# Row variance on GpSimd, roots in place, earlier key loads, and experts taken in pairs

### What is the reference?

```python
x = x + layernorm(attention(layernorm(x)))
x = x + layernorm(soft_moe(layernorm(x)))

# attention: 16 heads of 16; q, k turned by rotary angles
# heads 0-5: softmax; 6-9: hyperbolic distance; 10-15: q, k of unit length
tq = sqrt(1/curv + sum(q*q)); tk = sqrt(1/curv + sum(k*k))     # hyperbolic heads
qn = q / max(norm(q), 1e-12); kn = k / max(norm(k), 1e-12)     # cosine heads
...
# soft_moe: 16 experts with 16 slots each, hidden width 64
logits   = einsum('bnd,des->bnes', x_unit * scale, mu_unit)
dispatch = softmax(logits, axis=1)                   # over the rows
combine  = softmax(logits over all 256 slots)
slot_in  = einsum('bnd,bnes->besd', xn, dispatch)
h        = gelu(einsum('besd,edh->besh', slot_in, w1) + b1)
slot_out = einsum('besh,ehd->besd', h, w2) + b2
out      = einsum('besd,bnes->bnd', slot_out, combine)
```

### Which lines change?

In the projection, the five operations that turn row statistics into a variance leave VectorE; GpSimd does them in six, after its third and fourth remainders of a step. VectorE keeps the statistics themselves, and its reciprocal of the root moves to the beginning of the next step. ScalarE writes the roots of the hyperbolic lengths straight into the tile that is then scaled in place, without a copy. From step 7 on, two key loads are issued a step where it was one. In the experts stage, two experts share a product: the hidden layer of a pair fills 128 partitions, GELU is applied to the two diagonal blocks of a tile that is zero elsewhere, and the second product has the hidden tile as the standing operand and the weights moving, so that slots come out as rows and the four transposes behind it go. ScalarE copies the first rows of the next batch before the last deviation and the lengths' root instead of after them.

```diff
 NGRP = B * NT // U
-FAC = 11
+FAC = 10
+GVAR = 6
...
                     if m >= NT // U + 3:
-                        for g, i in early_k[:1]:
+                        for g, i in early_k[:2]:
                             load_keys(sp, k, d, 0, g, first_at[g], i)
...
                             load_queries(sp, k, d, 0, g, half, i)
-                        early_k, early_q = early_k[1:], early_q[4:]
+                        early_k, early_q = early_k[2:], early_q[4:]
                 for g, i in early_k:
...
+                def variance(m):
+
+                    x, s = stats[m % 2], st[m % 2]
+                    pool.wait_ge(bs_done, (m + 1) * U)
+                    if m >= 2:
+                        pool.wait_ge(xn_ready, (m - 1) * U)
+                    pick = x[:, :, :].rearrange("p n s -> p s n")
+                    g.tensor_tensor(s[:, 1, :], pick[:, 1, :], pick[:, 4, :], ALU.subtract).then_inc(var_ready, 1)
+                    g.tensor_tensor(s[:, 2, :], pick[:, 2, :], pick[:, 5, :], ALU.add).then_inc(var_ready, 1)
+                    g.tensor_tensor(s[:, 0, :], pick[:, 1, :], pick[:, 4, :], ALU.add).then_inc(var_ready, 1)
+                    pool.wait_ge(var_ready, m * GVAR + 3)
+                    g.tensor_tensor(s[:, 4, :], s[:, 1, :], s[:, 1, :], ALU.mult).then_inc(var_ready, 1)
+                    pool.wait_ge(var_ready, m * GVAR + 4)
+                    g.tensor_scalar(s[:, 4, :], s[:, 4, :], C / 4.0, None, ALU.mult).then_inc(var_ready, 1)
+                    pool.wait_ge(var_ready, m * GVAR + 5)
+                    g.tensor_tensor(s[:, 3, :], s[:, 4, :], s[:, 2, :], ALU.add).then_inc(var_ready, 1)
+
...
+                variance(0)
+                variance(1)
                 for m in range(NGRP + 1):
...
                         rest(old + 3)
+                    if m + 2 < NGRP:
+                        variance(m + 2)
                     if m < NGRP:
...
-                def variance(m):
-                    x, s = stats[m % 2], st[m % 2]
+                def row_stats(m):
+                    x = stats[m % 2]
+                    if m >= 2:
+                        dve.wait_ge(var_ready, (m - 1) * GVAR)
                     dve.wait_ge(x_loaded[m % 3], (m // 3 + 1) * 16)
...
                         v.bn_stats(x[:, u, :], X[:, m % 3, u, :]).then_inc(bs_done, 1)
-                    dve.wait_ge(bs_done, (m + 1) * U)
-                    if m >= 2:
-                        dve.wait_ge(xn_ready, (m - 1) * U)
-                    pick = x[:, :, :].rearrange("p n s -> p s n")
-                    v.tensor_tensor(s[:, 0, :], pick[:, 1, :], pick[:, 4, :], ALU.add).then_inc(var_ready, 1)
-                    v.tensor_tensor(s[:, 1, :], pick[:, 1, :], pick[:, 4, :], ALU.subtract).then_inc(var_ready, 1)
-                    v.tensor_tensor(s[:, 2, :], pick[:, 2, :], pick[:, 5, :], ALU.add).then_inc(var_ready, 1)
-                    dve.wait_ge(var_ready, m * VAR + 3)
-                    v.tensor_tensor(s[:, 4, :], s[:, 1, :], s[:, 1, :], ALU.mult).then_inc(var_ready, 1)
-                    dve.wait_ge(var_ready, m * VAR + 4)
-                    v.scalar_tensor_tensor(out=s[:, 3, :], in0=s[:, 4, :], scalar=C / 4.0, in1=s[:, 2, :],
-                                           op0=ALU.mult, op1=ALU.add).then_inc(var_ready, 1)
...
                     v.tensor_scalar(RN[:, :, :, :], RN[:, :, :, :], 1e-12, None, ALU.max).then_inc(fac_step, 1)
-                    v.tensor_copy(AU[:, :, 0, :], HT[:, :, 0, :]).then_inc(fac_step, 1)
-                    v.tensor_tensor(AU[:, :, 1, :], HT[:, :, 1, :],
+                    v.tensor_tensor(AU[:, :, 1, :], AU[:, :, 1, :],
                                     k["curv"][:, :].unsqueeze(1).to_broadcast([P, U, N_HYP]),
...
                     left = AR[:, :, :, :].rearrange("p n q h -> p n (q h)")
-                    dve.wait_ge(fac_step, n + 5)
+                    dve.wait_ge(fac_step, n + 4)
                     if m:
...
                     v.tensor_copy(AP3[:, :, :, 0], aug).then_inc(fac_step, 1)
+                    dve.wait_ge(fac_step, n + 5)
+                    v.tensor_scalar(F[:, :, 0, 6:12], F[:, :, 0, 6:12], HD ** 0.5, None, ALU.mult).then_inc(fac_step, 1)
                     dve.wait_ge(fac_step, n + 6)
-                    v.tensor_scalar(F[:, :, 0, 6:12], F[:, :, 0, 6:12], HD ** 0.5, None, ALU.mult).then_inc(fac_step, 1)
-                    dve.wait_ge(fac_step, n + 7)
                     v.tensor_tensor(left, aug, AP3[:, :, :, 0], ALU.subtract).then_inc(fac_step, 1)
+                    dve.wait_ge(fac_step, n + 8)
+                    v.tensor_copy(AP3[:, :, :, 1], left).then_inc(fac_step, 1)
                     dve.wait_ge(fac_step, n + 9)
-                    v.tensor_copy(AP3[:, :, :, 1], left).then_inc(fac_step, 1)
-                    dve.wait_ge(fac_step, n + 10)
                     v.tensor_tensor(AP3[:, :, :, 2], left, AP3[:, :, :, 1], ALU.subtract).then_inc(fac_step, 1)
...
                     m, u = group_of(i)
-                    dve.wait_ge(fac_step, m * FAC + 8)
+                    dve.wait_ge(fac_step, m * FAC + 7)
                     dve.wait_ge(qk_ready, i + 1)
...
-                variance(0)
+                row_stats(0)
+                row_stats(1)
                 normal(0)
-                variance(1)
                 normal(1)
...
                         lengths(m - 1)
+                    if mid and m + 1 < NGRP:
+                        normal(m + 1)
                     if m < NGRP:
...
                     if m + 2 < NGRP:
-                        variance(m + 2)
+                        row_stats(m + 2)
                     if mid:
...
                         evacuate(out + 2)
-                    if m + 2 < NGRP:
-                        normal(m + 2)
                     if mid:
...
                 def deviation(m):
-                    act.wait_ge(var_ready, (m + 1) * VAR)
+                    act.wait_ge(var_ready, (m + 1) * GVAR)
                     a.activation(st[m % 2][:, 4, :], st[m % 2][:, 3, :], ACT.Sqrt, bias=k["eps_ln"][:, :],
...
                     a.activation(RN[:, :, :, :], N2[:, :, 0:6].rearrange("p (n q) h -> p n q h", q=2), ACT.Sqrt)
-                    a.activation(HT[:, :, :, :], HN[:, :, :, :], ACT.Sqrt).then_inc(roots_ready, 1)
+                    a.activation(AU[:, :, :, :], HN[:, :, :, :], ACT.Sqrt).then_inc(roots_ready, 1)
...
                         evacuate(out + 2)
-                    if m + 2 < NGRP:
-                        deviation(m + 2)
                     if m + 1 < NGRP:
...
                         squares(now + 3)
+                    if m + 2 < NGRP:
+                        deviation(m + 2)
                     if m >= 2:
...
         w1 = sb("w1", [P, 2, E, HID])
-        b1T = sb("b1T", [HID, E])
-        w2 = sb("w2", [HID, E, C])
+        b1T = sb("b1T", [P, E])
+        b1p = sb("b1p", [P, E // 2])
+        w2 = sb("w2", [P, E // 2, C])
         b2r = sb("b2r", [P, 2, C])
...
         SIT = sb("SIT", [P, 2, SLOTS])
-        HT = sb("HT", [HID, SLOTS])
-        HG = sb("HG", [HID, SLOTS])
-        SOT = sb("SOT", [P, 2, SLOTS])
+
+        HT = sb("HT", [P, E // 2, 2 * S])
+        HG = sb("HG", [P, E // 2, 2 * S])
         SO = sb("SO", [P, 2, PAD])
...
                                  (w1[:, 1, :, :], d["w1"][:, P:C, :].rearrange("e p h -> p e h")),
-                                 (b1T[:, :], d["b1T"]),
-                                 (w2[:, :, :], d["w2"].rearrange("e h c -> h e c"))]:
+                                 (b1T[0:HID, :], d["b1T"]),
+                                 (b1T[HID:P, :], d["b1T"]),
+                                 (w2[0:HID, :, :], d["w2"].rearrange("(i r) h c -> r h i c", r=2)[0]),
+                                 (w2[HID:P, :, :], d["w2"].rearrange("(i r) h c -> r h i c", r=2)[1])]:
                     sp.dma_start(dst, src).then_inc(w_experts, 16)
...
                 g.memset(SO[:, :, C:CW], 1.0).then_inc(filled, 1)
+                g.memset(HG[:, :, :], 0.0).then_inc(filled, 1)
                 pool.wait_ge(w_rows, 16 * 4)
...
                 def hidden(b):
-                    dve.wait_ge(w_experts, 16 * (4 + E))
+                    if b == 0:
+                        dve.wait_ge(w_experts, 16 * (6 + E))
+                        pairs = b1T[:, :].rearrange("h (i r) -> h r i", r=2)
+                        for x in range(2):
+                            half = slice(x * HID, (x + 1) * HID)
+                            v.tensor_copy(b1p[half, :], pairs[half, x, :]).then_inc(b1_made, 1)
+                        dve.wait_ge(b1_made, 2)
                     dve.wait_ge(h_psum, b + 1)
-                    v.tensor_tensor(HT[:, :].rearrange("h (e s) -> h e s", s=S),
-                                    et_bank[1][0:HID, 0:SLOTS].rearrange("h (e s) -> h e s", s=S),
-                                    b1T[:, :].unsqueeze(2).to_broadcast([HID, E, S]), ALU.add).then_inc(h_ready, 1)
```

(58 more changed lines are left out.)

### What did one profiled run look like?

One profiled execution on the slowest core, in us unless ns is written; L12 is line 12 of the kernel. 1 busy time (PEld: TensorE's weight loads), 2 busy tenths in 40 slices (PEclk: granted clock), 3 DMA queues, 4 the chain that ended last, 5 costly groups with the idle time before them and its releaser, 6 DMA issues. The chain is left out here.

```text
span 3439.7 us, 42670 instructions
## 1 busy us (share of the span) xinstructions
PE 2660.2 (77%) x14988; PEld 1119.6 (33%) x14988; DVE 2417.3 (70%) x4343; ACT 2805.4 (82%) x3164; POOL 2041.5 (59%) x1434
## 2 busy tenths in 40 slices
PE   6777688787887777877877887887887864868776
PEld 3454422222222222222222222222222213757655
DVE  6988677778876767777677777766777725575562
ACT  4665589999999999999999999999999993342441
POOL 4655456767767677776777767766877762021121
PEclk9888799889888989989999888888899876877876
DMA  2364720212005020300502121040100005010100
GB/s 86 110 152 129 169 66 3 55 30 53 14 2 102 5 53 18 66 15 2 101 6 53 25 54 20 2 98 9 34 14 16 4 2 139 25 49 25 50 25 25
DMA packets 143268, 163.85 MB, mean 48 GB/s; under 512 B 49616, under 2 KB 119120, under 8 KB 141008
## 3 DMA queue, kind: packets, MB, share of 16 engines
q1 hardware_dynamic: 143056, 161.13, 20.4%
HBM read 108.53 MB, written 52.56 MB: 47 GB/s over the span
## 5 line engine op out<-in xcount | busy, mean ns | idle before, releaser
L1491 DVE TENSOR_REDUCE b_mxp<-b_side 128x1 f32<-128x512 f32 (+3 forms) x1600 | 908.6, 606 | 392.0 <-PE b_side L1213 239.2
L1365 POOL TENSOR_TENSOR b_EH<-b_A 128x1024 f32<-128x1024 f32 (+3 forms) x320 | 521.3, 1639 | 674.7 <-DVE b_A L1503 674.3
L1298 ACT ACTIVATE b_E<-b_score 128x1024 f32<-128x1024 f32 x960 | 842.7, 902 | 59.8 <-PE b_score L1175 34.2
L1380 POOL TENSOR_TENSOR b_A<-b_A,b_M 128x1024 f32<-128x1024 f32 (+3 forms) x320 | 672.6, 2120 | 15.9 <-ACT b_A L1325 15.9
L1195 PE MATMUL b_out<-b_E,b_V 128*17 128x512 f32 (+3 forms) x3840 | 526.1, 623 | 1.2 <-ACT b_E L1298 1.2
L1503 DVE TENSOR_SCALAR b_A<-b_side 128x512 f32<-128x512 f32 (+1 forms) x640 | 382.7, 632 | 160.6 <-PE b_side L1227 157.4
L1370 POOL TENSOR_TENSOR b_A<-b_A,b_EH 128x1024 f32<-128x1024 f32 (+3 forms) x160 | 389.9, 2457 | 3.1 <-ACT b_EH L1306 3.1
L1464 DVE TENSOR_TENSOR b_A<-b_A,b_EH 128x1024 f32<-128x1024 f32 (+3 forms) x160 | 341.3, 2170 | 21.9 <-ACT b_EH L1306 21.8
L1319 ACT ACTIVATE b_A<-b_A,k_eps_dis,k_root 128x1024 f32<-128x1024 f32 (+1 forms) x320 | 352.9, 1163 | 0.0
L1172 PE MATMUL b_score<-k_QS,k_KS 102*128 102x512 bf16 (+3 forms) x800 | 249.5, 387 | 95.0 <-ACT b_E L1298 83.6
L1313 ACT ACTIVATE b_A<-b_A 128x2048 f32<-128x2048 f32 (+3 forms) x160 | 266.2, 1664 | 11.6 <-POOL b_A L1370 11.4
(11 more groups left out here) (231 smaller groups left out, 4662.6 us busy)
## 6 DMA issues: line engine op xcount, KB each, us to landing
parts<-a_TS SPq DMA_DIRECT2D x32, 768.0 KB
k_QS<-parts SPq DMA_DIRECT2D x132, 128.0 KB
b_M<-m_dram SPq DMA_DIRECT2D x16, 1024.0 KB, 5.2
v_dram<-a_V SPq DMA_DIRECT2D x16, 544.0 KB, 3.0
b_V<-v_dram SPq DMA_DIRECT2D x16, 544.0 KB, 5.1
a_X<-x SPq DMA_DIRECT2D x16, 512.0 KB, 7.1
y_dram<-b_YT SPq DMA_DIRECT2D x64, 128.0 KB, 2.0
c_Y<-y_dram SPq DMA_DIRECT2D x16, 512.0 KB, 6.6
```

The costliest lines, as they stand in the source:

```text
L1298: a.activation(E[:, n % 2, 2 * half:2 * half + 2, c0:QT], score[half][:, :, c0:QT], ACT.Exp).then_inc(e_ready, 1)
L1365: g_.tensor_tensor(hyp_tile(EH, n, half), x, x, ALU.mult).then_inc(sq_done, 1)
L1380: ins = g_.tensor_tensor(x, x, M[:, hh, c0:QT], ALU.subtract)
L1491: v.tensor_reduce(mxp[:, j * G + h, c:c + 1], src[:, 0:wide], AX_X, ALU.min if g == HYP_G else ALU.max).then_inc(side_free, 1)
```

### How long did it take before?

| | |
|---|---|
| median of three runs | 3440.86 us |
| the profiled execution | 3441.52 us, span 3439.7 us |
| PE busy (share of span) | 2660.2 us (77%) |
| DVE busy | 2417.3 us (70%) |
| ACT busy | 2805.4 us (82%) |
| POOL busy | 2041.5 us (59%) |

### What was expected?

Only the outer stages were to gain: the experts' chain of small products and the projection's nearly full VectorE. Pairs 54, early copies 9, projection 10 and key loads 3 sum to 76 us, giving 3365 us, between 3345 and 3390.

### Faster or slower?

The edit saved 3.0% of the run time.

The median went from 3442.13 us to 3336.24 us, four runs each; the ratio is 0.970 with a 95% interval of 0.9671 to 0.973. The forecast was 3365 us with 3345 as its lower end, so the direction was right and the gain was too small: 76 us were expected, and about 106 came.

A forecast was written before the change was run, and what follows sets the result against it.

The forecast's parts named there:

- Variance: Projection: six small operations a step leave nearly full VectorE, 0.17 us each, at most 16 us in 16 steps, 10 us taken.
- Roots in place: Projection: no separate size given; within the six small operations a step leaving VectorE, 10 us taken for all.
- Two key loads a step: Boundary to attention: the last two key loads, issued in 3.16 us just before that stage, move ahead, 3 us.
- Expert pairs: Experts: paired products shorten the chain by 13 us for three batches and 15 us for the last, 54 us in all.
- The hidden layer: Experts, batch 2: from 64 to 32 matmul instructions, from 6.98 us to about 3.5 us.
- The output layer: Experts, batch 2: from 64 to 16 instructions of 256 moving columns, 13.83 us to 3.72 us, 10.1 us less.
- Early copies of the next batch's rows: Experts: they act on VectorE's 4.79 us wait at the first logits, 3 us at each of three boundaries, 9 us.
- The way to slower: Projection: six dependent operations ahead of GpSimd's last rotation, over 1.5 us each, end at 3474 us; slower 0.02.

### Why the gain was larger than predicted

The kernel became faster by 106 us instead of 76, and 3336 us lies below the range. Each part was put back alone, and by the length of its stage the pairs of experts are worth 48.6 us, the variance off VectorE 30.8 us, the early copies of rows 17.7 us and the second key load a step 3.9 us. The main cause of the miss is one term: the variance of the rows in the projection. Taking it off VectorE, with one more small operation, was sized at 10 us, by 0.17 us for each of six a step and with 16 us as the most, and it gave 30.8 us: with the variance put back on VectorE alone, the projection stage took 408.2 us instead of 377.4. In that place, right behind the row statistics, the operations wait for the GpSimd instruction that is running: the means of the five were 351 to 994 ns. With the same five operations on VectorE, but in a place where GpSimd is idle, they were 152 to 164 ns and the stage took 388.3 us. The step that failed is the price of such an operation. It had been read in the last step of the projection, where GpSimd does nothing, and not in the steps that are repeated. For the idle place the forecast of 10 us would have been near, 388.3 - 377.4 = 10.9 us; the other 19.9 us are the wait for GpSimd, which it left out.

The two outer stages gained 104.0 us in the profiled executions, 28 more than forecast. The variance is 20.8 of these, the early copies of rows 8.7, the key loads 0.9 and what was not tried alone 2.5, and the pairs of experts take 5.4 back; half a microsecond is left over.

Term by term, as the forecast had them:

- **Variance, 10 us forecast, 30.8 us measured.** That a stage in which VectorE is nearly full gains when work leaves VectorE was right; the size was a third, since the wait for GpSimd was missing from it. By the Trainium skill (SBUF — State Buffer, section "Who interferes with whom") a VectorE instruction with two SBUF inputs contends with a GpSimd instruction that reads SBUF, and the one that issues second blocks until the first is done. The traces agree: 0.65 to 1.07 us beside GpSimd's instructions, 0.15 to 0.16 us without them, and in the step that was read each long one ended within 0.04 us of a GpSimd instruction. The wait stands in the duration, not in the idle time.
- **Roots in place, without the copy, counted as one of the six operations.** The copy's row said 0.70 us a step, and with the copy put back the stage was 0.1 us longer, less than the 1.1 us by which it varies with the same code (376.3 to 377.4 us). The next operation takes over the wait, 622 ns on average instead of 161. One tiny operation less in a row of them gives nothing where the first one waits for another engine.
- **Two key loads a step, 3 us forecast, 3.9 us measured** with one load a step again. Near: the attention stage then began after the last loads were issued, as before.
- **The remaining 2.5 us of the projection** (37.3 - 30.8 - 0.1 - 3.9) are left for the moved reciprocal, what else differs, and the variation of 1.1 us; they were not tried alone.
- **Expert pairs, 54 us forecast, 48.6 us measured** with the experts one at a time again. The sum of the two products came out near, 11.9 + 0.7 = 12.6 us instead of 13.6 in the batch that was read, but by two errors that nearly cancel, which is luck. The hidden layer was to fall from 6.98 to 3.5 us with half as many instructions, and fell to 6.26; in batch 0 it rose from 6.68 to 7.01 us. The granted clock was 0.50 there before, the lower of its two levels (1.2 GHz), and 0.57 on average in batch 2 of after, and each instruction now loads 128 columns of weights instead of 64 (weight loads filled 6.16 of the 6.26 us), so half the instructions take about twice the time each. In batch 0, at 0.50, one took 7.01 / 32 = 0.219 us, and the old output layer had shown the same for 128 columns, 13.83 / 64 = 0.216 us at 0.50, against 6.98 / 64 = 0.109 us for 64. The output layer was to take 3.7 us, after sixteen instructions with 128 standing columns at a granted clock of 1.00; with 32 standing columns it took 1.93 us at 0.50.
- **Early copies of the next batch's rows, 9 us forecast, 17.7 us measured** with the copies put back. The forecast took part of VectorE's wait of 4.79 us for the first logits, 3 us a boundary. With the copies late that wait is there, behind TensorE's first group of logits, which took 6.27 us at a granted clock of 0.59. With them early the first group took 3.72 us at 1.00, ahead of its use, and the wait of 1.85 us for the second group came in its place. From the end of the last variance before this boundary to the start of the fourth group it was 23.4 us with the copies late and 18.8 us with them early, 4.6 us less. The average over the three boundaries is 5.9 us; the other two were not taken apart.
- **The way to slower**, six dependent operations holding up GpSimd's last rotation, did not come about: GpSimd does the first in 0.65 us and the others in 0.20 to 0.22 us, in the gap in which it had waited for VectorE. In the step that was read its last rotation began 0.08 us after VectorE's product was there (198.94 + 0.67 = 199.61 us). The waits before rotations fell from 115.4 us in 41 to 53.5 us in 28, in about as many steps.

The granted clock of the projection rose from 0.86 to 0.93, and one could take the gain for an effect of the clock. In a step of the kernel before, TensorE stands idle for 4.05 us while VectorE is late, and then its next projection takes 3.73 us at a granted clock of 0.50, the lower level, instead of 1.88 us at 1.00:

```profile
215.52 1.06 PE L850 MATMUL a_tq<-k_identb,a_ST 128*102 128x128 bf16 x8 [4.05 <-DVE a_TS L639]
...
217.23 3.73 PE L833 MATMUL a_qk<-a_w,a_xT 128*128 128x512 f32 x4
```

VectorE's waits for this projection fell from 22.0 to 9.0 us, in about as many steps. But its waits for ScalarE's middle parts rose at the same time, from 4.3 to 18.2 us, and its idle time in the stage stayed nearly the same (414.7 - 332.1 = 82.6 us, 377.4 - 296.9 = 80.5 us). With the variance on VectorE it was 408.2 - 329.8 = 78.4 us in the old place, at a granted clock of 0.87, and 388.3 - 305.2 = 83.1 us where GpSimd is idle, at 0.92. So the stage's length goes with VectorE's busy time, 35.2 us less of it after the change, and moving five VectorE operations alone, to where GpSimd is idle, raised the clock from 0.87 to 0.92: the clock is a consequence. That none of the gain then passes through it is argued, not shown.

### What carries over to other kernels?

Read the price of a small operation where it stands, at its mean in the repeated steps, not from the tail of a stage: on VectorE the same operation cost 163 or 994 ns, depending on whether GpSimd was working. Before such work is moved to another engine, look for a place in the same engine's program where its rival is idle; here that alone gave 19.9 of the 30.8 us that leaving VectorE gave. And a tiny operation with a long duration may hold a wait that its successor inherits, so count what remains of the group, not its busy row: the copy that had 0.70 us a step gave nothing when it went, and the operation behind it rose from 161 to 622 ns. When small products are joined, count the standing columns that are loaded as well as the instructions.

### What was unexpected in the hardware?

Sixteen matmul instructions (eight products) with 32 standing and 256 moving columns, on four column groups in turn, took 1.93 us at a granted clock of 0.50, 0.12 us each, while sixteen with 128 standing and 256 moving columns took 6.27 us at 0.59 on average, 0.39 us each. By the Trainium skill (TensorEngine Tiling (Array Packing), section "Key Properties") different tiles can load weights and multiply in parallel. The rows fit that, by the 0.12 us from one to the next. One such instruction lasts 634 ns by its group:

```profile
L2215 PE MATMUL c_et<-c_w,c_HG x64: 631/634/637, 2971.3 to 3305.1; 128*32 128x256 f32 x64
```

The 634 ns say little by themselves, as instructions with 128 standing columns last up to 796 ns each while 16 of them follow one another in 6.27 us. No run put all pairs on the same columns of the array, so that the overlap comes from the column groups is argued and not shown.

The wait for GpSimd is not only in the projection. In the experts stage of after, two variance operations of 16 elements took 0.59 and 0.65 us while GpSimd added beta, where the one before them took 0.18 us:

```profile
3235.95 3.79 POOL L1717 TENSOR_TENSOR c_XN<-c_XN,c_beta 128x256 f32<-128x256 f32 x4 [2.20 <-DVE c_XN L1798]
...
3238.29 0.18 DVE L1743 TENSOR_TENSOR c_st_o<-c_stats_o 128x16 f32<-128x16 f32 x1
3238.51 0.59 DVE L1745 TENSOR_TENSOR c_st_o<-c_st_o 128x16 f32<-128x16 f32 x1
3239.13 0.65 DVE L1747 SCALAR_TENSOR_TENSOR c_st_o<-c_st_o 128x16 f32<-128x16 f32 x1
```

The last of them ends at 3239.78 us, and GpSimd's last addition at 3239.74 us.
